# A cross-attention stage reordered: next scores ahead of a tile's transposes, copies ahead of the next exponential, waits for half tiles

### What does this kernel compute?

```python
qc = _heads(x @ Wcq + bcq)                    # 16 heads of 16
kc = _heads(cross_input @ Wck + bck)          # 64 context rows
vc = _heads(cross_input @ Wcv + bcv)
attc = jnp.einsum('bhqd,bhkd->bhqk', qc, kc) * scale
y = y + jnp.einsum('bhqk,bhkd->bhqd', jax.nn.softmax(attc, axis=-1), vc)
y = y.transpose(0, 2, 1, 3).reshape(x.shape[0], T, C)
return y @ Wp + bp
```

### What does the change do?

`pe_cross_turns` issues scores(t+2) ahead of T(t) instead of behind it; the `beside` work stays behind T(t). T(t) waits for the copies of the tile before by halves: its first four transposes for the first copy, its last four for the second. `act_cross_probs` issues exp(0), exp(1), copies(0), copies(1), exp(2), copies(2), exp(3), copies(3), where before it was exp(0), exp(1), copies(0), exp(2), copies(1), exp(3), copies(2), copies(3). `pe_cross_values` waits for the copies of tile 3 by halves too, and for the shares chunk by chunk. The new parameters `scored`, `ahead` and `behind` are given by no caller.

```diff
--- before.py
+++ after.py
@@ -790,25 +790,24 @@
                                            start=True, stop=True)
             ins.then_inc(s["scores"], 1)
 
-        def pe_cross_turns(pe, s, it, cfg, b, beside=None):
+        def pe_cross_turns(pe, s, it, cfg, b, beside=None, scored=2):
             for t in range(QT):
+                if scored <= t + 2 < QT:
+                    pe_cross_scores(pe, s, it, cfg, b, t + 2)
                 pe.wait_ge(s["probs"], it * QT + t + 1)
-                if t >= 1:
-                    pe.wait_ge(s["pT"], (it * QT + t) * 2)
                 for r in range(H // 2):
+                    if t >= 1 and r % 4 == 0:
+                        pe.wait_ge(s["pT"], (it * QT + t) * 2 - 1 + r // 4)
                     ins = nc.tensor.transpose(PS[:, 4 + r // 4, (r % 4) * P:(r % 4 + 1) * P],
                                               region("Pr", (t % 2) * 1024 + r * P, P), ident)
                     if r % 4 == 3:
                         ins.then_inc(s["pT_psum"], 1)
-                if t + 2 < QT:
-                    pe_cross_scores(pe, s, it, cfg, b, t + 2)
-                    if beside is not None:
-                        beside(t)
-
-        def pe_cross_values(pe, s, it, cfg, b, free67=None):
+                if t + 2 < QT and beside is not None:
+                    beside(t)
+
+        def pe_cross_values(pe, s, it, cfg, b, free67=None, ahead=None, behind=None):
             kv = cfg["kv"]
             nch, d, n4 = kv["nch"], kv["d"], 4 // kv["nch"]
-            pe.wait_ge(s["pT"], (it * QT + QT) * 2)
             pe.wait_ge(s["shifted"], it * QT + QT)
             pairs, rows = P // (2 * d), 2 * d
             for c in range(nch):
@@ -816,16 +815,22 @@
                     free67()
                 for i in range(pairs):
                     r = c * pairs + i
+                    if c == 0 and i % (pairs // 2) == 0:
+                        pe.wait_ge(s["pT"], (it * QT + QT) * 2 - 1 + i // (pairs // 2))
                     ins = nc.tensor.matmul(PS[rows * i:rows * (i + 1), av_bank(kv, c), :],
                                            values_of(kv, b, slice(r * rows, (r + 1) * rows)),
                                            pT_of(kv, r), start=True, stop=True)
                 ins.then_inc(s["av"], n4)
                 if c == 0:
-                    pe.wait_ge(s["shares"], it * 4 + 4)
+                    if ahead is not None:
+                        ahead()
                     for x in range(nch):
+                        pe.wait_ge(s["shares"], it * 4 + (x + 1) * n4)
                         for t in range(QT):
                             ins = nc.tensor.transpose(PS[:, x, t * P:(t + 1) * P], shares_of(x)[:, t * P:(t + 1) * P], ident)
                         ins.then_inc(s["share_psum"], n4)
+                    if behind is not None:
+                        behind()
 
         def act_cross_q(act, s, it, cfg):
             kv = cfg["kv"]
@@ -842,9 +847,10 @@
                 pr = region("Pr", (t % 2) * 1024, 1024)
                 nc.scalar.activation(pr, pr, ACT.Exp).then_inc(s["probs"], 1)
             exp(0)
+            exp(1)
             for t in range(QT):
-                if t + 1 < QT:
-                    exp(t + 1)
+                if t >= 2:
+                    exp(t)
                 for i in range(2):
                     act.wait_ge(s["pT_psum"], (it * QT + t) * 2 + i + 1)
                     to = region(("PT", "y")[i], 0, 4 * T).rearrange("p (r n) -> p r n", r=4)[:, :, t * P:(t + 1) * P]
```

### What did one profiled run look like?

The page is one execution under the profiler, slowest core; times in us unless marked ns, Lnnn a source line. Parts: engine busy times, 40 slices in busy tenths (PEclk is TensorE's granted clock), DMA queues, the critical chain, the costliest instruction groups (busy, mean ns, idle before and its releaser), DMA issues.

```text
span 2678.2 us, 31639 instructions
## 1 busy us (share of the span) xinstructions
PE 2368.1 (88%) x11514; PEld 1582.4 (59%) x11514; DVE 1294.4 (48%) x2748; ACT 909.0 (34%) x2037; POOL 657.0 (25%) x643
## 2 busy tenths in 40 slices
PE   5898979888869959999689897999998888999998
PEld 3454655545535647777344465644455665888885
DVE  5766266563465551111385826365744448333335
ACT  3444236353335212222254623245632211111113
POOL 4034241113301322222110013210012104444434
PEclk9989989999879969999799998999999979999999
DMA  6000000000000232221100000000000000676754
GB/s 223 1 1 1 0 1 1 1 1 1 0 8 1 123 120 67 100 98 61 57 17 1 1 1 1 0 1 1 1 1 17 0 32 37 218 231 221 231 170 159
DMA packets 46986, 147.68 MB, mean 55 GB/s; under 512 B 5824, under 2 KB 30528, under 8 KB 38784
## 3 DMA queue, kind: packets, MB, share of 16 engines
q1 hardware_dynamic: 35440, 114.87, 12.3%
q0 software_dynamic: 11424, 31.21, 3.9%
HBM read 119.84 MB, written 26.21 MB: 55 GB/s over the span
## 4 chain that ended last, share of the span: by engine, by line
PE 75%; DVE 14%; ACT 4%; issue 3%; POOL 1%; DMA 1%; ACTq 0%; POOLq 0%; DVEq 0%; SPq 0%
PE PS L2432 8%; PE PS L993 6%; PE PS L984 6%; PE PS L587 6%; PE PS L2121 5%; PE PS L2135 5%; PE PS L617 4%; PE PS L2446 4%; PE PS L528 3%; PE PS L943 3%; PE PS L2263 3%; DVE arena L691 3%; PE PS L567 3%; PE PS L774 2%; PE PS L1188 2%
## 5 line engine op out<-in xcount | busy, mean ns | idle before, releaser
L648 ACT ACTIVATE arena<-PS,arena 128x512 f32<-128x512 f32 (+3 forms) x512 | 305.7, 605 | 206.2 <-DVE arena L691 173.2
L691 DVE TENSOR_REDUCE arena<-PS 128x1 f32<-128x512 f32 (+3 forms) x512 | 273.4, 584 | 137.7 <-PE PS L593 84.7
L587 PE MATMUL PS<-arena 64*128 64x512 f32 (+3 forms) x1024 | 294.0, 568 | 30.8 <-ACT arena L648 20.2
L299 POOL TENSOR_TENSOR arena<-arena 128x4 f32<-128x4 f32 x41 | 46.9, 1145 | 756.9 <-DVE arena L310 443.1
L2432 PE MATMUL PS<-arena 128*128 128x256 f32 (+2 forms) x1128 | 215.1, 347 | 0.9 <-DVE arena L2477 0.9
L2432 PEld LDWEIGHTS PS<-arena 128*128 128x128 f32 (+1 forms) x1128 | 181.8, 182 | 28.7 <-issue 1.3
L587 PEld LDWEIGHTS PS<-arena 64*128 64x128 f32 x1024 | 104.2, 187 | 142.5 <-ACT arena L648 93.8
L617 PE MATMUL PS<-arena 128*128 128x128 f32 x1280 | 172.8, 280 | 16.4 <-ACT arena L648 12.8
L872 POOL TENSOR_TENSOR arena<-arena 128x512 f32<-128x512 f32 (+2 forms) x108 | 88.8, 825 | 381.5 <-ACT arena L843 375.9
L617 PEld LDWEIGHTS PS<-arena 128*128 128x128 f32 x1280 | 139.4, 143 | 71.4 <-ACT arena L648 48.0
L984 PE MATMUL PS<-arena 128*128 128x512 f32 x384 | 168.0, 594 | 3.1 <-ACT arena L1001 3.1
(11 more groups left out here) (398 smaller groups left out, 3945.7 us busy)
## 6 DMA issues: line engine op xcount, KB each, us to landing
arena<-e SPq DMA_DIRECT2D x49, 1088.0 KB, 5.4
arena<-e SPq DMA_DIRECT2D x8, 2048.0 KB, 9.2
arena<-yslots SPq DMA_DIRECT2D x22, 512.0 KB, 7.4
arena<-w3a SPq DMA_DIRECT2D x1, 4106.0 KB, 14.0
yslots<-zeros SPq DMA_DIRECT2D x1, 4096.0 KB, 32.2
arena<-w3b SPq DMA_DIRECT2D x1, 3593.0 KB, 20.2
arena<-w0a SPq DMA_DIRECT2D x1, 2054.0 KB, 13.1
arena<-w0f SPq DMA_DIRECT2D x1, 2052.0 KB, 21.0
```

The lines of the kernel that those rows point to most:

```text
L587: ins = nc.tensor.matmul(PS[:, hh, 0:w], q[:, t * P:(t + 1) * P], k[:, 0:w], start=True, stop=not cfg["causal"])
L648: nc.scalar.activation(PRB[m % 6][:, 0:w], PS[:, hh, 0:w], ACT.Exp, bias=nmax[:, m:m + 1], accum_out=rsum[:, col:col + 1]).then_inc(s["pro ...
L691: nc.vector.tensor_reduce(nmax[:, m:m + 1], PS[:, hh, 0:w], AX, ALU.max, negate=True).then_inc(s["nmax"], 1)
```

### How fast was the old version?

| | |
|---|---|
| median of 3 runs | 2678.07 us (2677.98 to 2680.01) |
| the profiled execution's own time | 2680.02 us |
| its span in the trace | 2678.2 us |
| busy: PE, DVE, ACT, POOL | 2368.1, 1294.4, 909.0, 657.0 us |
| T(t), L799, all twelve stages | 384 transposes, 71.8 us busy |

### What happened to the run time?

Faster: a run takes 0.64% less time than it did.

The changed kernel takes 2659.89 us (median of 6 runs, 2659.45 to 2669.03) against 2679.04 us (6 runs, 2675.57 to 2682.01) for the kernel before. The ratio is 0.9936, with an interval of 0.9921 to 0.9952. The medians are 19.2 us apart; the ratio makes it 17.1 us off, between 12.9 and 21.2. (In all that follows, "off" is worked out from such a ratio, against runs of the kernel before that were made along with it.) The forecast of 2665 us is 5 us too long, and the time lies in its range. The profiled execution, one of the longer of the six, took 2664.29 us with a span of 2662.5, 15.7 us less than the span before.

The account below looks back on a forecast made before the run. TensorE held 75% of the chain, so gains count where it starts earlier. Stage gains of 12.0 us plus 1 of clock took 13 us off, from 2680.02 to 2667.0 profiled, and from the median 2678.07 to 2665; range 2654 to 2675.

Parts of the forecast that it names:

- The loop, 2.77 us a tile: Cross-attention stages: ScalarE's queue T(t), copies(t), exp(t+1), T(t+1) is late next; 5.54 us from T(1) to T(3), against 7.25.
- Stages 1 and 2, "Gain 1.0 each, 2.0": T(1) starts as before; T(2), no longer behind scores(3), starts about 1.1 us earlier; gain 1.0 us each at T(3).
- Stages 3 and 4, 2.95: T(1) keeps its place within 0.1 us and the shorter loop brings T(3) forward: gain 1.55 and 1.4 us.
- Stages 5 and 7, 0.65 each: scores(2) behind VectorE's addition makes T(1) 1.0 us later; with the shorter loop T(3) still gains 0.65 us each.
- Stage 6, 0.4: The chain passes GpSimd, so the loop wins nothing; the chunk wait starts L827's first half 0.4 us earlier.
- Stage 8, 1.75: T(1) 1.3 us later behind scores(3), T(3) gains 1.06 us; half waits remove the values' 0.69 us wait.
- Stages 9 to 12, 3.55: VectorE decides exp(2) and exp(3); only copies behind the last exp go: 1.07 us in 9 and 11, 0.7 in 10 and 12.
- The clock, "I take a gain of 1": TensorE's clock in the twelve stages: between -4 and +13 us, taken as a gain of 1.
- The added waits, taken at nothing: TensorE's 5 to 7 new waits a stage, some 66: at most 9 us in all, taken as no cost.
- the second rival: The gain is hidden by POOL's fold or VectorE's normalisations; only the chunk wait is left, 2673.5 us, or 2678; chance 0.15.
- the first, the clock that comes back: TensorE's clock returns with shorter waits: the 12 us and up to 13 more, 2653 us; chance 0.19.
- ScalarE's queue turned round: Slower rival: exp(2), behind copies(1), waits for a late T(1); total +7 us, 2685 us; chance 0.06.

Follow-up runs that it names:

- e5: Four unread matmuls shaped like scores in TensorE's wait ahead of T(0), stages 1 and 2, on the kernel before; 2673.63 us, ratio 0.9982.
- e6: The changed kernel with scores(2) of stages 5 to 12 ahead of the wait for the previous block's output; 2658.95 us, ratio 0.9933.
- e7: The changed kernel with unread 128x512 matmuls behind T(1) and T(2) of stages 9 to 12; 2656.56 us, ratio 0.9921.
- e8: e7 with GpSimd's two additions of stages 9 and 11 waiting until VectorE has spread all shares; 2649.87 us, ratio 0.9907.
- e9: e8 with one unread matmul behind T(1) and one behind T(2) in stages 3 to 8 too; 2643.02 us, ratio 0.9872.
- e3: The changed kernel with whole waits again for T(t), the values and the shares' transposes; 2662.01 us, ratio 0.9936.
- e2: The kernel before with only copies(1) and copies(2) moved ahead of exp(2) and exp(3); 2677.82 us, ratio 0.9985.

### Why was the prediction right, step by step?

**The loop, 2.77 us a tile: right.** 2.75 and 2.77 in stage 4, and 5.53, 5.54 and 5.52 from T(1) to T(3) in stages 3, 5 and 8, where 5.54 was forecast. What was called late next, ScalarE's own queue, is what the chain of after shows.

**Stages 1 and 2, "Gain 1.0 each, 2.0": far too small**, 6.83 and 8.43 measured. The step that failed is "with the clock taken as it was in the same stage", and with it "T(1) starts as before": T(1) came 2.8 us earlier, 8.81 us behind scores(0) where it was 11.62 and 11.70. I followed the order of TensorE's work but not the wait in front of it: one piece of 1.1 us, moved into the wait ahead of T(0), brought the scores, T(1) and most of the update matmuls back from 1.2 to 2.4 GHz. e5 shows 10 us of it with nothing reordered. The forecast's own sign of being wrong, a clock that moves by more than a tenth, came true here, in stage 8 (0.60 to 0.80) and in stage 6 (0.65 to 0.81).

**Stages 3 and 4, 2.95:** 2.32 + 1.22 = 3.54, near it by two errors. T(1) did not stay "within 0.1 us of its old place": it came 0.69 and 0.49 us earlier behind scores(0), on half of copies(0), and in stage 4 it took 1.06 us, not the 1.45 I charged. So T(3) came 2.36 and 2.21 us earlier, not 1.55 and 1.4. Behind it, at 1.2 GHz, stage 4 lost 1.0 us again, and stage 3 loses 1.3 in e6, e7 and e8.

**Stages 5 and 7, 0.65 each: right up to T(3)**, which came 0.59 and 0.58 us earlier. T(1) came 1.07 us later behind scores(0), as forecast, and T(0) 1.12 us behind the addition's end (338.65 - 337.53). Behind T(3) the clock made 0.35 and 1.53 of it. But "Here the edit also costs" holds for 0.35 us at most: in e6 T(1) is early again, and VectorE's subtraction holds exp(2) instead.

**Stage 6, 0.4: right**, 0.35. The chain of after, from GpSimd's fold to TensorE (before: the earlier trace rows):

```profile
381.64 0.46 POOL arena L878
...
383.38 0.44 DVE arena L925
...
383.87 1.72 PE PS L830 x8
```

The transposes now follow the first of the two copies, 0.49 us after its start. The loss named there, work behind GpSimd at 1.2 GHz, came as well: the eight transposes took 1.72 us where they took 1.09.

**Stage 8, 1.75:** 3.64. The "scores(3), 2 us at the lower clock" that was to delay T(1) by 1.3 us ran at 2.4 GHz, and T(1) came 0.5 us earlier, behind half of copies(0); T(3) came 3.65 us earlier, not 1.06. The 0.69 us of the values' wait were not won. Timeline, T(1) and the values (before: the earlier trace rows):

```profile
717.38 1.06 PE L801 MATMUL PS<-arena 128*128 128x128 f32 x8 [0.53 <-ACT arena L857]
...
724.80 2.68 PE L820 MATMUL PS<-arena 128*32 128x512 f32 x8
```

The values start without a wait, 0.73 us sooner behind T(3), but take 2.68 us where they took 1.93: their second half stands behind the second copy, which ends at 725.50, 0.70 us into them. From T(3) to the shares' transposes it takes 4.51 us where it took 4.50.

**Stages 9 to 12, 3.55: too large**, 0.53 measured. In stage 9 T(3) started 1.08 us earlier behind scores(0), as forecast (1.07), and half of it was lost behind it, where "TensorE runs without a wait" but at 1.2 GHz. In stages 10 and 12 T(2) ran at 1.2 GHz, and copies(2), now in front of exp(3), were late with it. Stage 10, sub(3), the second copy of tile 2, exp(3), T(3) (before: the earlier trace rows):

```profile
1654.81 1.23 DVE L903 TENSOR_TENSOR arena<-PS,arena 128x1024 f32<-128x1024 f32 x1
...
1656.79 0.60 ACT L857 ACTIVATE arena<-PS 128x512 f32<-128x512 f32 x1 [0.26 <-PE PS L801]
1657.29 1.05 ACT L848 ACTIVATE arena<-arena 128x1024 f32<-128x1024 f32 x1
1658.39 1.97 PE L801 MATMUL PS<-arena 128*128 128x128 f32 x8 [1.63 <-ACT arena L848]
```

The subtraction ends at 1656.04 and exp(3) starts 1.25 us later, where the forecast had 0.36. At 2.4 GHz the term is there: in e8 T(3) starts 1.06 us earlier behind scores(0) in stages 9 and 11 and 0.68 in 10 and 12 (forecast 1.07 and 0.7). The stages gain 3.0 us each there; the rest is clock.

**The clock, "I take a gain of 1": the wrong term.** By e5 it was worth 10 us in stages 1 and 2 alone, near the upper end of 13 that I gave it for all twelve, and between the stages it took back some 6, a loss that I had bounded at 1 to 2 us in stage 6 alone. That the forecast came near the time is luck in good part, with errors of both signs: 13.3 us too little in stages 1 and 2, 1.9 too little in stage 8, 3.0 too much in stages 9 to 12, and 9.5 us between the stages that were not in the sum. It had 12 us of shorter waits and 1 of clock; measured in the stages are 6.0 and 19.2. The Trainium skill (TensorE: Matmul & The Clock Gate, Part 1) says that recent activity releases the throttle. e5, e7 and e9 agree, 0.60 to 0.79 with unread matmuls alone. Stage 10 shows the limit of reading it as "every denser stage faster": TensorE is busy 12.27 of 16.83 us before and 12.29 of 17.00 after, and the clock fell from 0.70 to 0.61.

**The added waits, taken at nothing: right for the whole** (e3), though they bring T(3) 0.49 us forward in stages 3 and 8. By the diff they are 68, not "some 66", and 0.4 x 12 in the second rival is 4.8, not 4.6, which decides nothing. **The rivals:** by its mechanism the first, the clock that comes back, is what happened in the stages, and the losses between them kept the total near the forecast; the hidden gain is true of stage 6 alone; ScalarE's queue turned round in stages 1 and 2 of e2, and in 10 and 12 of the change.

### What carries over to other kernels?

Before pricing a new order of a waiting engine, list its waits with the granted clock behind each: a short piece moved into the wait may be worth more than the wait (here 1.1 us of scores for some 5 us of clock a stage). Run the parts of a change alone, since what one is worth hangs on what ends last beside it: the half wait moved T(3) of stage 9 by 0.48 us in the old order, and by 0.01 in the new. And when one engine gets faster, look at which two others now meet.

### What did the runs show of the hardware?

VectorE's copy of 128x512 f32 within its memory takes 0.42 us alone and up to 2.22 beside a GpSimd TENSOR_TENSOR of 128x1024. The four of e7, shortest, median and longest in ns:

```profile
L927 DVE COPY arena<-arena x4: 413/1190/2217, 1620.2 to 1624.6; 128x512 f32<-128x512 f32 x4
```

The transposes that wait for the first two copies (L832 in e7) start at 1622.27 and 1624.41, 0.3 us behind the ends of GpSimd's two instructions (1621.93 and 1624.07). The Trainium skill (SBUF — State Buffer, Who interferes with whom) says that a VectorE copy can use a pair of ports that it shares with GpSimd, that this pair is an exclusive lock, and that the one that issues later is blocked for the whole instruction of the other. These rows agree. In e8, where GpSimd starts behind the copies, all four take 0.42 or 0.43 us.

TensorE's clock also fell in stretches where it was busy without a break (165.7 to 169.1 of after, at 0.50). The last wait ahead of that one, 1.54 us, had ended at 164.04; the kernel before has the same wait of 1.54 us there, ending at 168.05, and stayed at 2.4 GHz. No run here tells why, and which of two like stages has the higher clock changes between executions (stages 1 and 2: 0.88 and 1.00 in after, 1.00 and 0.88 in e3).
